# A graph layer and a gated expert layer: VectorE's loop over steps made single, and the extremes over partitions turned on TensorE

### What is the reference?

```python
edge_index = jnp.stack([src, dst])                       # 200,000 edges, sorted by dst
h = layernorm(x); xt = h @ W.T + b
out = segment_sum(xt[src], dst); deg = segment_sum(ones, dst)
x = x + out / (deg + 1.0)[:, None]                       # first layer
...
h = (layernorm(x) @ W_gat).reshape(M, HEADS, NUM_EXPERTS)
a_src, a_dst = (h * att_src).sum(-1), (h * att_dst).sum(-1)
e = leaky_relu(a_src[src] + a_dst[dst], 0.2)             # softmax over the edges of each dst
agg = segment_sum(h[src] * alpha[:, :, None], dst)
scores = layernorm(agg + b_gat).reshape(M, HEADS, NUM_EXPERTS).mean(1)
x = x + sum over the top 2 of 4 experts of w * (gelu(h @ W1 + b1) @ W2 + b2)
```

### What was edited?

VectorE's two nested loops become one over pairs of steps, with the two halves written out. The base of a step's keys and the flag that says whether its tile goes on are written by GpSimd into `step_now` instead of being kept by VectorE. The scale of the mean is folded into the sum of the degree. The extremes go over partitions by two transposes on TensorE with a reduction on VectorE between them, and GpSimd's `iota_hi` and its load of the count of pairs come earlier.

```diff
@@ -120,7 +120,7 @@
     WSTEP = NE_X * D * HID // P // NT
     WIDE = NE_X * D * HID // P - (NT - 1) * WSTEP
     IP, IS, IHALF = 0, NT, 2 * NT + 1
-    FIN = 9
+    FIN = 8
 
     xpad = nc.dram_tensor("x_pad", ((NT + 2) * P, D), F32, kind="Internal").ap()
     xnext = nc.dram_tensor("x_next", ((NT + 2) * P, D), F32, kind="Internal").ap()
@@ -202,7 +202,8 @@
         low16 = sb("low16", [P, CK], F16, g1)
         acc_y = sb("acc_y", [P, AGW], F32, g1)
         fresh = sb("fresh", [P, 4], F32, g1)
-        later = sb("later", [P, 2], F32, g1)
+        step_now = sb("step_now", [P, 2, 2], F32, g1)
+        step_src = sb("step_src", [P, 2], F32, g1)
         info = sb("info", [1, IHALF + 1], I32, g1)
         latch = sb("latch", [1, 8], I32, g1)
         tiles = sb("tiles", [1, NT], I32, g1)
@@ -276,6 +277,8 @@
         Rsh = sb("Rsh", [P, NTP, HEADS], F32, g3)
         ext = sb("ext", [P, 16], F32, g3)
         extr = sb("extr", [P, 16], F32, g3)
+        ext_col = sb("ext_col", [16, 1], F32, g3)
+        ext_row = sb("ext_row", [16, P], F32, g3)
         Gk = sb("Gk", [P, HEADS], F32, g3)
         Gk1 = sb("Gk1", [P, HEADS], F32, g3)
         nlev = sb("nlev", [P, 1], I32, g3)
@@ -312,6 +315,9 @@
         edges2_loaded = sem("edges2_loaded")
         small_loaded = sem("small_loaded")
         ext_reduced = sem("ext_reduced")
+        ext_turned = sem("ext_turned")
+        ext_spread = sem("ext_spread")
+        steps_over = sem("steps_over")
         nlev_ready = sem("nlev_ready")
         atable_ready = sem("atable_ready")
         atable_stored = sem("atable_stored")
@@ -645,12 +651,15 @@
                 return (nc.gpsimd.tensor_copy(H[:, ds(tile, 1), :].rearrange("p a n -> p (a n)"), hst[:, :]),
                         nc.gpsimd.tensor_copy(latch[:, 2:3], latch[:, 3:4]))
 
-            def fetch(q):
+            def fetch(q, now=True):
 
                 pool.wait_ge(eb_turned, q + 1)
                 pool.sem_inc(pool_pace, 1)
-                keeps.link(nc.gpsimd.tensor_scalar(row_idx[:, :], row_at[:, :], float(ALLROWS), None, ALU.min),
-                           nc.gpsimd.tensor_copy(latch[:, 3:4], latch[:, 4:5]))
+                ready = [nc.gpsimd.tensor_scalar(row_idx[:, :], row_at[:, :], float(ALLROWS), None, ALU.min),
+                         nc.gpsimd.tensor_copy(latch[:, 3:4], latch[:, 4:5])]
+                if now:
+                    ready.append(nc.gpsimd.tensor_copy(step_now[:, ds(q & 1, 1), :].rearrange("p a n -> p (a n)"), step_src[:, :]))
+                keeps.link(*ready)
                 pool.sem_inc(pool_pace, 1)
                 pool.indirect_dma_start(eb[0:CK, :], None, etab, bass.IndirectOffsetOnAxis(ap=row_idx[:, 0:1], axis=0)).then_inc(erows_in, 16)
@@ -659,18 +668,20 @@
             with pool.Fori(0, NT) as u:
                 q0 = steps_before(pool, u)
                 passes = passes_of(pool, u)
+                nc.gpsimd.tensor_copy(step_src[:, 0:1], base_of[:, ds(u, 1)])
+                nc.gpsimd.memset(step_src[:, 1:2], 0.0)
                 nc.gpsimd.tensor_copy(row_at[:, :], jf[:, ds(u, 1)]).then_inc(pool_rows, 1)
                 pool.wait_ge(pool_rows, u + 1)
                 pool.sem_inc(pool_pace, 1)
                 with pool.Fori(0, passes) as p:
                     with keeps.body(q0 + p, 4):
                         fetch(q0 + p)
-                        keeps.link(*keep(q0 + p, u),
+                        keeps.link(*keep(q0 + p, u), nc.gpsimd.memset(step_src[:, 1:2], 1.0),
                                    nc.gpsimd.tensor_scalar(row_at[:, :], row_at[:, :], float(P // GRAIN), None, ALU.add))
                     pool.sem_inc(kept, 1)
             Q = all_steps(pool) * 2
             with keeps.body(Q, 4):
-                fetch(Q)
+                fetch(Q, now=False)
                 keeps.link(*keep(Q))
             pool.sem_inc(kept, 1)
             for n in range(1, 4):
@@ -679,13 +690,12 @@
                     keeps.skip(1)
                 pool.sem_inc(kept, 1)
 
-            pool.wait_ge(ext_ready, 1)
-            nc.gpsimd.partition_all_reduce(extr[:, :], ext[:, :], P, RED.max).then_inc(ext_reduced, 1)
+            pairs = edge_pairs(pool)
+            pool.wait_ge(steps_over, 1)
             nc.gpsimd.iota(iota_hi[:, :], [[1, NHI], [0, VAL]], base=0, channel_multiplier=0,
                            allow_small_or_imprecise_dtypes=True).then_inc(iota_hi_ready, 1)
             pool.wait_ge(nlev_ready, 1)
             levels = pool.value_load(nlev[0:1, 0:1], min_val=1, max_val=1 << 17)
-            pairs = edge_pairs(pool)
             with pool.Fori(0, levels) as lv:
 
                 pool.wait_ge(atable_stored, lv * 16 + 16)
@@ -1036,6 +1046,11 @@
                 h_product(Q + n)
                 turn_xn(Q + n)
             h_product(Q + 2)
+
+            pe.wait_ge(ext_ready, 1)
+            nc.tensor.transpose(PS[0:16, 6, 0:P], ext[:, :], identf[:, :]).then_inc(ext_turned, 1)
+            pe.wait_ge(ext_spread, 1)
+            nc.tensor.transpose(PS[:, 7, 0:16], ext_row[:, :], identf[0:16, 0:16]).then_inc(ext_turned, 1)
 
             pe.wait_ge(nlev_ready, 1)
             levels = pe.value_load(nlev[0:1, 0:1], min_val=1, max_val=1 << 17)
@@ -1383,10 +1398,10 @@
                 return (vec.tensor_scalar(kint[:, :], turned_i, 7, None, ALU.arith_shift_right),
                         vec.tensor_scalar(lowi[:, :], turned_i, P - 1, None, ALU.bitwise_and))
 
-            def make_keys(q, u):
+            def make_keys(q, h):
 
                 v.wait_ge(oh_ready, q * SCN + 1)
-                fin.link(vec.tensor_scalar(keyf[:, :], kint[:, :], base_of[:, ds(u, 1)], float(FAR), ALU.subtract, ALU.min),
+                fin.link(vec.tensor_scalar(keyf[:, :], kint[:, :], step_now[:, h, 0:1], float(FAR), ALU.subtract, ALU.min),
                          vec.tensor_copy(low16[:, :], lowi[:, :]))
                 fin.link(vec.scalar_tensor_tensor(key16[:, :], keyf[:, :], -float(FAR), iota_win[:, :], ALU.max, ALU.subtract))
@@ -1401,16 +1416,13 @@
             def add_sums(n, h):
 
                 v.wait_ge(dense_done, n + 1)
-                vec.scalar_tensor_tensor(acc_y[:, :], acc_y[:, :], fresh[:, 0:1], PSF[:, ds(h * 512 + PSY * 512, AGW)],
+                vec.scalar_tensor_tensor(acc_y[:, :], acc_y[:, :], fresh[:, h:h + 1], PSF[:, (h + PSY) * 512:(h + PSY) * 512 + AGW],
                                          ALU.mult, ALU.add).then_inc(added, 1)
                 v.wait_ge(added, n + 2)
 
             def degrees():
-                fin.link(vec.tensor_scalar(dgs[:, 0:1], acc_y[:, D:D + 1], 1.0, None, ALU.add))
-                fin.mark(vec.reciprocal(dgs[:, 1:2], dgs[:, 0:1]))
-
-            def means():
-                fin.link(vec.tensor_scalar(dgs[:, 2:3], dgs[:, 1:2], wsc[:, 3:4], None, ALU.mult))
+                fin.link(vec.tensor_scalar(dgs[:, 0:1], acc_y[:, D:D + 1], 1.0, wsc[:, 2:3], ALU.add, ALU.mult))
+                fin.mark(vec.reciprocal(dgs[:, 2:3], dgs[:, 0:1]))
 
             def add_mean(n):
                 v.wait_ge(x_in, n * 16 + 16)
@@ -1445,10 +1457,8 @@
 
                 if k == 5:
                     degrees()
-                if k == 6:
+                if k == 7:
                     fin.catch()
-                    means()
-                if k == 7:
                     add_mean(n)
                 if k == 9:
                     fin.catch()
@@ -1470,46 +1480,40 @@
             link(*take_run())
             v.sem_inc(keys_taken, 1)
             fin = Chain(v, body_steps)
-            with v.Fori(0, NT) as u:
-                q0 = steps_before(v, u)
-                passes = passes_of(v, u)
-                vec.memset(fresh[:, 2:3], 0.0).then_inc(left_steps, 1)
-                v.wait_ge(left_steps, u + 1)
-                v.sem_inc(dve_go, 1)
-                with v.Fori(0, passes) as p:
-                    q = q0 + p
-                    with fin.body(q, FIN + 5):
-                        make_keys(q, u)
+            half = all_steps(v)
+            with v.Fori(0, half) as i:
+                for h in range(2):
+                    q = i * 2 + h
+                    with fin.body(q, FIN + 4):
+                        make_keys(q, h)
                         for k in range(SCN):
                             one_hots(q, k)
                             if k == 14:
                                 v.wait_ge(eb_turned, q + 3)
                                 fin.mark(*take_run())
+                            if k == 4:
+                                add_sums(q, h)
                             if k == 6:
-                                fin.mark(vec.tensor_copy(fresh[:, 0:2], later[:, :]), vec.memset(fresh[:, 2:3], 1.0))
-                            if k == 4:
-                                add_sums(q, q & 1)
-                                fin.mark(vec.tensor_copy(later[:, :], fresh[:, 1:3]))
+                                v.sem_inc(dve_go, 1)
```

(22 more changed lines are left out.)

### What did one profiled run look like?

One profiled execution on the slowest core, in us unless ns is written; L12 is line 12 of the kernel. 1 busy time (PEld: TensorE's weight loads), 2 busy tenths in 40 slices (PEclk: granted clock), 3 DMA queues, 4 the chain that ended last, 5 costly groups with the idle time before them and its releaser, 6 DMA issues. The chain is left out here.

```text
span 2740.9 us, 78368 instructions
## 1 busy us (share of the span) xinstructions
PE 2351.8 (86%) x26231; PEld 1938.8 (71%) x26231; DVE 2207.2 (81%) x7485; ACT 1683.7 (61%) x2363; POOL 1099.5 (40%) x1499
## 2 busy tenths in 40 slices
PE   4678899998899975888888988888888669999999
PEld 3567787777777764777777777777777546666666
DVE  7878888888888866999999998989899875565556
ACT  3545555555555536777777777777777545555554
POOL 1023322222322225777777777777777300000000
PEclk8989999999999996999999999999999889999999
DMA  5300000000000023212121221212121110000000
GB/s 161 125 15 24 24 24 24 24 24 24 24 24 24 24 82 81 36 32 36 32 36 32 36 36 32 36 32 36 32 36 32 50 36 15 15 8 15 15 8 17
DMA packets 112472, 97.63 MB, mean 36 GB/s; under 512 B 41851, under 2 KB 96027, under 8 KB 112315
## 3 DMA queue, kind: packets, MB, share of 16 engines
q1 hardware_dynamic: 83675, 85.14, 10.5%
q0 software_dynamic: 28768, 12.15, 4.8%
HBM read 79.84 MB, written 23.76 MB: 38 GB/s over the span
## 5 line engine op out<-in xcount | busy, mean ns | idle before, releaser
L699 POOL DMA_INDIRECT rows<-att_table,istage x848 | 839.5, 990 | 282.8 <-issue 280.0
L1060 PE MATMUL PS<-M,S 128*128 128x260 f16 x6784 | 791.6, 277 | 158.7 <-DVE M L1618 158.5
L1060 PEld LDWEIGHTS PS<-M,S 128*128 128x128 f16 x6784 | 657.6, 98 | 273.7 <-issue 166.8
L761 ACT CAST C<-PS 128x392 f16<-128x392 f32 x800 | 400.8, 501 | 405.0 <-PE PS L983 405.0
L991 PE MATMUL PS<-XR,C 128*128 128x257 f16 x2499 | 610.2, 279 | 0.0
L992 PE MATMUL PS<-XR,C 128*128 128x256 f16 x2499 | 609.8, 278 | 0.0
L823 ACT ACTIVATE ST<-lob,minus_node 128x1024 f16<-128x1024 f16 x432 | 460.0, 1135 | 4.6 <-DMA lob<-lo_rows 4.6
L828 ACT ACTIVATE ST<-ST 128x4096 f16<-128x4096 f16 x108 | 390.7, 3617 | 0.1
L1396 DVE TENSOR_TENSOR Sl<-iota_two,low 128x512 f16<-128x512 f16 x800 | 353.6, 442 | 32.1 <-DVE shift L1441 7.9
L983 PE MATMUL PS<-OHC,Sl 128*128 128x98 f16 x3200 | 286.6, 212 | 80.0 <-DVE OHC L1398 79.8
L983 PEld LDWEIGHTS PS<-OHC,Sl 128*128 128x128 f16 x3200 | 227.3, 100 | 126.7 <-issue 93.8
(11 more groups left out here) (326 smaller groups left out, 2466.7 us busy)
## 6 DMA issues: line engine op xcount, KB each, us to landing
lob<-lo_rows SPq DMA_DIRECT2D x108, 256.0 KB
rows<-att_table,istage POOLq DMA_INDIRECT x848
xin<-x_pad SPq DMA_DIRECT2D x50, 128.0 KB
x_next<-xnew SPq DMA_DIRECT2D x50, 128.0 KB, 1.7
XR<-x_next SPq DMA_DIRECT2D x7, 896.0 KB, 11.2
x_pad<-in_x_dram SPq DMA_DIRECT2D x1, 6250.0 KB
out_dram<-XR SPq DMA_DIRECT2D x12, 512.0 KB
W_see<-in_L_ffn_W_dram SPq DMA_DIRECT2D x100, 56.0 KB
```

The source lines that it names most:

```text
L699: pool.indirect_dma_start(rows[:, h, k, :], None, atable, bass.IndirectOffsetOnAxis(ap=istage[:, h * BC + k:h * BC + k + 1], axis=0)).then ...
L761: nc.scalar.copy(C[:, h, :, k * CPS * WN:(k + 1) * CPS * WN].rearrange("p a (w r) -> p w a r", r=WN), PS[:, k % 2, 0:CPS * KW].rearrange(" ...
L1060: last = nc.tensor.matmul(PS[:, j, 0:HIV], S[:, h, r, j * P:(j + 1) * P], M[:, h, r, part * HIV:(part + 1) * HIV], start=False, stop=False ...
```

### How fast was the old version?

| | before |
|---|---|
| median of 3 runs (lowest, highest) | 2749.38 us (2748.79, 2751.85) |
| profiled execution, its span | 2742.74 us, 2740.9 us |
| TensorE busy, mean granted clock | 2351.8 us (86%), 0.956 |
| VectorE busy | 2207.2 us (81%) |
| ScalarE busy | 1683.7 us (61%) |
| GpSimd busy | 1099.5 us (40%) |

### Did it help?

Change in run time: -4.3%.

| | before | after |
|---|---|---|
| median of the runs (lowest, highest) | 2750.61 us (2748.79, 2752.52) | 2630.02 us (2629.32, 2631.83) |
| ratio after to before | | 0.9569 (95% interval 0.9558 to 0.9581) |
| profiled execution, its span | 2742.74 us, 2740.9 us | 2629.75 us, 2628.0 us |
| one step of the first layer (first start to last, over 49) | 16.90 us | 14.53 us |
| TensorE waits for one-hots, L983 before, L993 after | 79.8 us | 3.9 us |

The kernel is 120.6 us faster. The forecast was 2663 us, 2640 to 2688: the way was right, the gain larger than the range allowed.

A forecast was written before the change was run, and what follows sets the result against it. VectorE paces the first layer's 50 steps; without its boundary a step takes 15.2 us, near TensorE's 15.3 us need. 2749.4 - 85 (50 x 1.7) - 1.5 (behind the loop) = 2663 us, 8 times in 10 between 2640 and 2688.

The forecast's parts named there:

- VectorE's boundary between steps held the loop back: First layer, between steps: VectorE sets the pace; of 2.79 us between one-hots, 2.0 go mid-body, 1.5 to 1.6 a step.
- TensorE needs about 16.90 - 1.58 = 15.3 us a step: First layer: TensorE's need without its mean wait for one-hots, perhaps somewhat less; new step put at 15.2 us.
- VectorE's own step was forecast at "about 15.0 us": First layer, after the change: VectorE's step falls to about 15.0 us, near or under TensorE's.
- the jump back over the body: End of VectorE's new loop body: an estimated 0.7 to 1 us of the jump remains every second step.
- the forecast of 0.4 us: Inside VectorE's step: a memset, a small link and a copy fall out, an estimated 0.4 us.
- VectorE stood idle over loop ends and loads: Nearly every tile boundary: VectorE stands 1.64 us while it ends two loops and loads two numbers.
- The turned extremes: Behind the loop: transposes and VectorE links cost 1.5 us more, about 3 of 4.5 us go; net gain 1 to 2.
- the iota ran early: Behind the loop: GpSimd's iota runs earlier; of VectorE's 4.5 us standing there about 3 go.
- The way to a slower kernel: Jump over the doubled body costs VectorE about 7 us every second step; kernel about 2765 us; slower given 0.03.

### Why the forecast had the way right and the size too small

- **VectorE's boundary between steps held the loop back: right, and it is the main cause.** In the nested loops VectorE had 2.79 us or more between its last one-hot of a step and the next step's first, 2.89 in the mean, and TensorE, which multiplies these one-hots, waited for it. The single loop leaves 0.69 us, and the step falls from 16.90 to 14.53 us. With the loop's part of the change alone the kernel took 2630.6 us, with the whole change 2630.0, before 2745.9 to 2750.6 in two sets of runs. With two loads, the link of the flag and an inner loop put back between the new steps the kernel took 2716.1 us: 89 of the 119 us hang on these. Of the other 30 us most lie in the same place by the traces: the stretch was 2.36 us in the mean there and 2.89 in the kernel before, 0.5 us a step or about 26 us. What these are (the key base read through a register, the rest of the outer loop) was not taken apart. The lighter work inside a step is a small part of it.

- **What failed: "TensorE needs about 16.90 - 1.58 = 15.3 us a step".** The forecast took the need as the mean step less the mean wait and put the new step at 15.2 us, close to it; the step measured 14.53, with TensorE busy without a gap. The mean wait of 1.58 us was a mean over two kinds of steps. In the old trace TensorE often waited 2.4 us and then ran a while at 1.2 GHz; such a step needed 16.3 us instead of 14.7, and so found the next one-hots already made and waited only 0.26 us. In the mean the short waits looked like little room, but they were time lost to the clock, which fell only behind long waits. 16 of 47 steps lost 1.6 us so, 26 us in all, 0.55 of the 0.8 us by which 15.3 is too much. The rest is that a step with a wait in it needs 14.7 to 15.0 us even at the full clock, and one without needs 14.51. Without waits the clock stays at the full level (1.00 from 300 to 700 us of the new trace, 0.96 to 0.97 from 300 to 900 of the old). The steps of the two kinds stand in the old timeline; a look at waits one by one, with the clock beside them, would have given 14.7. With one load of a number put back into each step a step took 15.03 us, which no TensorE that needs 15.3 could do.

- The Trainium skill, "TensorE: Matmul & The Clock Gate", section "HAM oscillation — how this bites in real kernels", tells of a kernel whose waits bring the clock to half rate again and again. The old trace agrees as to the direction, with 0.57 granted in 4 us behind a wait of 2.41 us; but behind two other waits of 2.40 and 2.41 us the clock stayed at 1.00, so the length of a wait alone did not decide here.

- **VectorE's own step was forecast at "about 15.0 us": too long, and this failed too.** It is 14.53 us less the third of a microsecond that it now waits for TensorE (16.6 us in 50 waits), 14.2 us. The forecast left 0.7 to 1 us in every second step to the jump back over the body, an estimate behind which stood no row; the jump costs nothing that the trace shows, as both boundaries are 0.69 us. So the boundary gave 2.2 us a step and not 1.5 to 1.6. An inner loop around every step, with its ends and jumps, gave 2624.8 us, no slower. Inside the step the forecast of 0.4 us was about right: from the first one-hot to the last, less the recorded waits for TensorE, 14.03 - 0.15 = 13.88 us before and 13.82 - 0.34 = 13.48 after. Both errors were needed for the miss: a VectorE step of 15.0 us beside a TensorE of 14.5 would still have given about 2653 us, inside the range, as the kernel with one load shows (15.03 us a step, 2650 us).

- **That VectorE stood idle over loop ends and loads: of the two it was mostly the loads.** One load in each step cost 22 us and two cost 51, 0.5 us of VectorE's time each, about 1.1 of the 2.2 us that went. The kernel before had one boundary with a turn of the inner loop and no loads, and it was 0.86 us long, not 2.79; this row could have settled the question ahead of the change. The Trainium skill, "DMA: Bandwidth & Descriptors", section "Latency and other measured facts", gives about 0.6 us as the floor of a `tensor_load`. This case does not agree, if that is the instruction that the profile calls TENSOR_LOAD: it took 0.30 to 0.32 us with one load in each step, and 0.5 us with the register instructions behind it, and the measurement decides here.

- **The turned extremes: net 1 to 2 us forecast, nothing measurable found.** Put alone into the old kernel they gave a ratio of 0.9993 (0.9983 to 1.0002). That leaves room for 1 to 2 us. The parts went the way told: VectorE first used the result 1.98 us behind the start of the last extreme (913.33 to 915.31) instead of 0.94 (1028.02 to 1028.96), 1.0 us more where 1.5 was forecast, and the iota ran early, so that VectorE waited 0.82 us where it had waited 4.46, 3.6 us less where 3 was forecast. Counted from the last step's keys, TensorE cleared its sums 57.2 us later (866.7 to 923.89), and 59.7 us later (867.4 to 927.13) with the single loop and GpSimd's reduction; and the span of the whole was 3.0 us less in the first of those two executions (2628.0 and 2631.0), but the medians, 2630.0 and 2630.6, do not confirm a gain.

Rows of after on the extremes and the iota, from the timeline of VectorE and GpSimd:

```profile
913.33 0.16 DVE L1531 COPY ext<-wmax 128x3 f32<-128x3 f32 x1
915.31 0.17 DVE L1541 TENSOR_SCALAR sc<-extr 128x2 f32<-128x2 f32 x1
...
919.72 0.58 DVE L1520 TENSOR_TENSOR Tad<-ADs,Tad 128x52 f16<-128x52 f32 x4
921.13 0.17 DVE L1565 TENSOR_SCALAR Gk<-Gk 128x4 f32<-128x4 f32 x1 [0.82 <-DVE Tad L1520]
...
905.29 0.42 POOL L695 IOTA iota_hi<- 128x260 f16 x1 [0.81 <-DVEq L1516]
```

- **The way to a slower kernel, a jump of some 7 us over a longer body, did not come:** the boundary with the jump is 0.69 us long, like the one without.

### What carries over to other kernels?

Where one engine paces another through a few buffers, take what the second needs from its single steps, each with its own wait and granted clock, and not from the mean period less the mean wait: a short wait can be an engine slowed by its clock and no lack of room. A number loaded from memory into a pacing engine's stream at each turn of a loop costs a fixed time (here 0.5 us of VectorE each, 22 us for one and 51 us for two over 50 steps), a loop level itself little (0.13 us a step, which did not lengthen the step); let another engine with time to spare look such values up and pass them as data. A gain ends where the other engine's need begins: here at 14.5 us. VectorE waits 0.3 us a step there, so a further cut on VectorE alone should have little to give, which no run tested; and these 0.3 us are no full cushion, as a load of 0.5 us lengthened the step by 0.50.

### What did the runs show of the hardware?

- Inside the loop TensorE's granted clock fell only behind waits of 2 us and more, and not behind all of them. In the kernel before, 14 of 16 waits of 2.4 us were followed by a fall and 2 of 15 waits of 2.1 us; with the old boundary put back around the new steps it was 11 of 23 waits of 2.06 us. Waits of 0.3 to 1.1 us, 45 of them with two loads put back into each step, brought none. What decides at 2.1 to 2.4 us stays open.
- The falls did little to the time of the kernel before, about 0.3 us each, since VectorE set the pace: a step with a fall and the one after it took 16.57 + 17.38 = 33.95 us, two steps without 16.82 + 16.82 = 33.64. For the most part they ate the waits, and made TensorE look closer to its limit than it was.
- VectorE's jump from the end of a body of two steps back to its start is not to be seen between its instructions (0.69 us at both boundaries); with an inner loop as well, one boundary in two grew by 0.25 us.
- A number loaded into VectorE's registers took 0.31 us as an instruction and 0.5 us with the register instructions behind it, and each load made the stretch between one-hots about 0.5 us longer.
